# Retention stage: the score mask ahead of the rotary addition on VectorE, the decayed keys behind the gate on ScalarE

### What does this kernel compute?

```python
qkv = hidden_states @ W_qkv
q, k = rotary(q), rotary(k)
retention = (q @ k.T) * dk ** (-0.5) * decay_mask    # masked scores
out = retention @ v
normed = (out - mean(out)) * rsqrt(var(out) + eps)
gate = silu(hidden_states @ W_g)
proj_out = gate * normed @ W_proj
```

### What does the change do?

VectorE multiplies the scores of chunk `it-1` by the decay mask right after the rotary products of chunk `it`, ahead of their addition and of the residual addition. ScalarE makes the decayed keys of chunk `it` after the gate of chunk `it` and the copy of the transposed gated values of chunk `it-3`, not ahead of both. No instruction is added or taken away.

```diff
--- before.py
+++ after.py
@@ -1505,6 +1505,14 @@
                 e.tensor_mul(h4(rb)[:, :, 1, :], h4(pq)[:, :, 0, :],
                              h4(tb[:, 512:1024])[:, :, 1, :]).then_inc(
                                  ve.sem, ve.mark(("rb", it)))
+            if ok(j):
+                e.wait_ge(pe.sem, pe[("SC", j)])
+                if j >= 2:
+                    e.wait_ge(pe.sem, pe[("AV", j - 2)])
+                e.tensor_mul(sc[j % 2], K.ps[4][:, 0:256],
+                             Dm[:, pj_ * 256:(pj_ + 1) * 256]).then_inc(
+                                 ve.sem, ve.mark(("sc", j)))
+            if ok(it):
                 if it >= 2:
                     e.wait_ge(pe.sem, pe[("T", it - 2)])
                     e.wait_ge(se.sem, se[("kd", it - 2, 1)])
@@ -1513,12 +1521,6 @@
             if ok(it - 4):
                 xadd(it - 4, 1)
             if ok(j):
-                e.wait_ge(pe.sem, pe[("SC", j)])
-                if j >= 2:
-                    e.wait_ge(pe.sem, pe[("AV", j - 2)])
-                e.tensor_mul(sc[j % 2], K.ps[4][:, 0:256],
-                             Dm[:, pj_ * 256:(pj_ + 1) * 256]).then_inc(
-                                 ve.sem, ve.mark(("sc", j)))
                 e.wait_ge(pe.sem, pe[("ST", j)])
                 if j:
                     e.wait_ge(se.sem, se[("Sb", j - 1)])
@@ -1600,12 +1602,6 @@
                 if it >= 2:
                     e.wait_ge(pe.sem, pe[("ST", it - 2)])
                 e.copy(vv[it % 2], K.ps[BK[("v", it)]]).then_inc(se.sem, se.mark(("v", it)))
-                e.wait_ge(ve.sem, ve[("rot", it)])
-                for h in range(2):
-                    e.activation(kd[it % 2][:, h * 128:(h + 1) * 128],
-                                 qk[it % 2][:, 256 + h * 128:384 + h * 128], AF.Copy,
-                                 scale=kdec[:, 2 * p + h:2 * p + h + 1]).then_inc(
-                                     se.sem, se.mark(("kd", it, h)))
             if ok(it):
                 e.wait_ge(pe.sem, pe[("g", it)])
                 if it >= 2:
@@ -1616,6 +1612,13 @@
                 if i >= 2:
                     e.wait_ge(pe.sem, pe[("PJ", i - 2, 1)])
                 e.copy(gT[i % 2], K.psb[3][:, 512:1024]).then_inc(se.sem, se.mark(("gT", i)))
+            if ok(it):
+                e.wait_ge(ve.sem, ve[("rot", it)])
+                for h in range(2):
+                    e.activation(kd[it % 2][:, h * 128:(h + 1) * 128],
+                                 qk[it % 2][:, 256 + h * 128:384 + h * 128], AF.Copy,
+                                 scale=kdec[:, 2 * p + h:2 * p + h + 1]).then_inc(
+                                     se.sem, se.mark(("kd", it, h)))
             if ok(j):
                 e.wait_ge(ve.sem, ve[("S", j, 1)])
                 if j:
```

### What does the profiler show before the change?

One profiled execution on the slowest core, in us unless ns is written; L12 is line 12 of the kernel. 1 busy time (PEld: TensorE's weight loads), 2 busy tenths in 40 slices (PEclk: granted clock), 3 DMA queues, 4 the chain that ended last, 5 costly groups with the idle time before them and its releaser, 6 DMA issues. The chain is left out here.

```text
span 2983.7 us, 51975 instructions; the slowest of 8 cores (2950.6 to 2983.7 us)
## 1 busy us (share of the span) xinstructions
PE 2492.6 (84%) x13834; PEld 1190.6 (40%) x13834; DVE 1520.6 (51%) x2932; ACT 900.6 (30%) x1966; POOL 368.3 (12%) x1052
## 2 busy tenths in 40 slices
PE   6579999999989788777665668878788779999998
PEld 6445544554444323233221234434344423334343
DVE  4344433442334145555443647767677776357543
ACT  2132433433333200000000435545455535203510
POOL 3200000000000000000001113323233300011001
PEclk9989999999999888988877889999999989999999
DMA  8984846865774499999997462342523364256332
GB/s 263 226 192 132 168 104 144 168 126 134 149 138 104 120 178 199 197 174 181 184 230 260 95 146 78 90 117 79 128 86 104 128 224 136 78 170 212 120 124 96
DMA packets 130111, 445.99 MB, mean 149 GB/s; under 512 B 16340, under 2 KB 22100, under 8 KB 108712
## 3 DMA queue, kind: packets, MB, share of 16 engines
q0 software_dynamic: 33152, 194.79, 34.8%
q1 hardware_dynamic: 93240, 235.28, 24.8%
q10 hardware_dynamic: 3456, 12.58, 1.3%
HBM read 530.42 MB, written 71.57 MB: 202 GB/s over the span
## 5 line engine op out<-in xcount | busy, mean ns | idle before, releaser
L542 PE MATMUL psum<-mix_w,mix_hr 128*128 x1472 | 381.6, 406 | 122.4 <-DMA mix_w<-w2l 80.0
L542 PE MATMUL psum<-mix_w,mix_xgT 128*128 x1472 | 352.5, 382 | 21.6 <-DMA mix_w<-w1l 19.9
L1121 DVE TENSOR_TENSOR mix_acc<-mix_acc,psum 128x512 f32<-128x512 f32 x322 | 221.5, 688 | 218.8 <-PE psum L542 217.9
L542 PEld LDWEIGHTS psum<-mix_w,mix_hr 128*128 128x128 bf16 x1472 | 146.1, 102 | 344.9 <-issue 247.1
L1068 DVE COPY mix_hst<-psum 128x512 bf16<-128x512 bf16 x184 | 78.2, 425 | 380.8 <-PE psum L900 380.1
L1744 PE MATMUL psum<-xn,l1ffn_wq 128*128 128x512 bf16 x1024 | 236.1, 384 | 11.0 <-DVE l1ffn_wq L1816 11.0
L1775 PE MATMUL psum<-l1ffn_wq,l1ffn_h_g 128*128 128x512 bf16 x1024 | 232.1, 380 | 0.4 <-DVE l1ffn_s1s L1889 0.2
L1207 ACT ACTIVATE mix_h<-psum 128x512 bf16<-128x512 f32 x184 | 109.9, 597 | 317.9 <-PE psum L931 313.3
L542 PEld LDWEIGHTS psum<-mix_w,mix_xgT 128*128 128x128 bf16 x1472 | 137.4, 98 | 159.0 <-issue 29.6
L1166 ACT ACTIVATE mix_P<-psum,mix_nm 128x384 bf16<-128x384 f32 (+2 forms) x256 | 141.8, 559 | 165.4 <-DVE mix_nm L1036 127.9
L1239 ACT ACT_TABLE_LOAD x1 | 1.3, 1283 | 575.9 <-DVE mix_mv L1142 575.9
(11 more groups left out here) (241 smaller groups left out, 3843.4 us busy)
## 6 DMA issues: line engine op xcount, KB each, us to landing
mix_w<-w1l POOLq DMA_DIRECT2D x64, 1024.0 KB, 33.3
mix_w<-w2l POOLq DMA_DIRECT2D x64, 1024.0 KB, 23.8
l1ffn_wf<-wfl SPq DMA_DIRECT2D x64, 512.0 KB, 4.6
l1ffn_wf<-wpl SPq DMA_DIRECT2D x64, 512.0 KB, 4.0
mix_hr<-h_sc SPq DMA_DIRECT2D x88, 256.0 KB, 33.8
h_sc<-mix_hst SPq DMA_DIRECT2D x40, 512.0 KB, 2.6
mix_xg<-xnT_sc SPq DMA_DIRECT2D x16, 1024.0 KB, 14.9
l1attn_tab<-rot SPq DMA_DIRECT2D x64, 256.0 KB, 3.9
```

The costliest lines, as they stand in the source:

```text
L542: it = self.e.matmul(out, lhsT, ap, **kw)
L1121: e.tensor_add(a, a, ps).then_inc(ve.sem, ve.mark(("acc", s, u)))
```

### How long did it take before?

| what | value |
|---|---|
| time, median of 3 runs | 2993.97 us (2986.42 to 2996.95) |
| time of the profiled execution | 2985.29 us |
| span of its slowest core (core 3) | 2983.7 us |
| granted TensorE clock, mean of that core | 0.939 of full speed |
| TensorE busy, share of the span | 84% |
| first and last masking of scores (64 in all) | 1732.4 and 2386.0 us |
| TensorE busy, matmuls, clock in 1800 to 1900 us | 84.09 us, 490, 1.00 |
| the same in 1900 to 2000 us | 75.88 us, 434, 0.95 |
| the same in 2000 to 2100 us | 82.64 us, 478, 1.00 |
| share of the DMA engines busy in these three stretches | 0.25, 0.45, 0.26 |
| VectorE idle before the state update, each round | 1.63 us |
| AV starts in three rounds that follow one another | 1803.05, 1812.91, 1822.80 us |

### Faster or slower?

Change in run time: -2.3%.

The changed kernel takes 2924.22 us (median of 3 runs, 2920.84 to 2924.87), against 2993.97 us before. The ratio is 0.9769, with a 95% interval from 0.9738 to 0.98: faster by 69.75 us. The profiled execution's slowest core is core 1, span 2919.3 us. The mean granted clock is about what it was (0.935 on that core, 0.939 on core 3 before). In some executions the cores of one half of the chip run at a lower clock, whatever the kernel; the ratios and intervals here leave those out, while the median times of the experiments count every execution.

A forecast was written before the change was run, and what follows sets the result against it. The masked scores were taken to hold TensorE's attention-value product, then ScalarE's gate and gated copy to limit the round at about 8.85 us; 54 rounds x 1.0 us = 54 us, so 2994 - 54 = 2940 us, range 2908 to 2964 us.

The forecast's parts named there:

- the masked scores are the product's last input: Retention stage, TensorE: the attention-value product waits for the masked scores, done 0.57 us before it, and for no gate of its round.
- the whole 0.57 us: Gap between the masked scores' end at 1812.34 and the attention-value product's start, within TensorE's 1.58 us idle time.
- The next limit: ScalarE's gate and gated copy: output projection starts 1.0 us earlier, 0.27 us after the copy; round about 8.85 us.
- its work was put at 8.23 us: VectorE's work per round without its 1.63 us wait, leaving slack of half a microsecond in the new round.
- I count 54 rounds with the gain: Of the retention stage's 64 rounds, 54 gain 1.0 us each, 54 us; transfers slow stretches where weights arrive.
- the strongest way to no gain: Faster rounds meet table transfers sooner, weight bursts grow by the gain; with longer handover after gated copy, near 2992 us.

### Why was the prediction right, and where it was off?

The prediction was 2940 us, with a range of 2908 to 2964 us, and 0.94 for faster by over 0.3%. The time was 2924.22 us against 2993.97: 69.75 us less, where 54 us were forecast.

**Main cause: the mask came too late for TensorE.** Before, VectorE did the rotary addition and a residual addition (0.69 us each) ahead of masking the scores, and in nearly every one of the 64 rounds TensorE stood idle for some 1.6 us ahead of the attention-value product, which takes the masked scores. Moving the mask alone cut the round from 9.86 to 9.07 us and the stage by 47.9 us. The prediction said that the masked scores are the product's last input, and read this from the program against the profile, whose bracket named ScalarE's gate. With the decayed keys alone moved the gate came 0.67 us earlier and the product did not, and the bracket then named the keys. With only the order of TensorE's waits changed, so that the mask's came last, the product started 0.14 us after the mask's end instead of 0.57 us, and the bracket named it. So 0.43 us of the idle time lay in waits behind the mask's and not in the mask itself; the prediction took the whole 0.57 us as it stood, which cost its sum nothing, since the product no longer waits for the mask.

**The next limit was named and sized rightly.** The forecast was that the product would start with the end of the transposes ahead of it or 0.08 us later, and that the output projection would wait for gate and gated copy on ScalarE, a round of about 8.85 us with a handover of 0.27 us. Measured: 8.88 us and 0.26 us, with the product right behind the transposes. Nor is VectorE the limit: its work was put at 8.23 us, and in most rounds it stood idle for the 0.65 us that are left. Putting the gated copy ahead of the gate shortened that loop and brought the round to 8.61 us, so it was this loop that set it.

**The second half of the change pays only with the first.** Moving the decayed keys behind the gate changed the stage (first to last mask, mean of the cores) by +0.6 us by itself and by -13.3 us (605.6 to 592.3 us) on top of the moved mask. With the mask moved and the keys left ahead of the gate, rotary addition, keys, gate and copy follow one another up to the output projection, and the round is 9.07 us.

**The term that was too small: "I count 54 rounds with the gain".** The prediction took ten rounds off, because in stretches with arriving weights fewer matmuls fit (434 against 490 in 100 us) because of transfers. But such a stretch is not made of slow rounds. It has one long stall, in which VectorE waits for the rotary tables, and the rounds around it run at the full rate, but for the one right behind it (10.57 us before, 9.95 us after). Timelines of VectorE, first of the kernel before, then of the one after:

```profile
1937.31 0.69 DVE L1501 TENSOR_TENSOR l1attn_ra<-psum,l1attn_tab 128x512 f32<-128x512 f32 x1
1957.48 0.69 DVE L1501 TENSOR_TENSOR l1attn_ra<-psum,l1attn_tab 128x512 f32<-128x512 f32 x1 [10.41 <-DMA l1attn_tab<-rot]
```

```profile
1914.34 0.69 DVE L1501 TENSOR_TENSOR l1attn_ra<-psum,l1attn_tab 128x512 f32<-128x512 f32 x1
1933.74 0.69 DVE L1501 TENSOR_TENSOR l1attn_ra<-psum,l1attn_tab 128x512 f32<-128x512 f32 x1 [10.63 <-DMA l1attn_tab<-rot]
```

One wait of 10.41 us before and of 10.63 us after. All waits for tables together take 35.4 us before and 32.6 us after on the slowest cores, in 4 rounds each, and 34.6 and 35.2 us in the mean of the eight cores. That transfers are behind them is likely and not tested: the DMA engines' busy share is 1.00 to 1.04 from 1940 to 1956 us before, and a table, which takes 3.9 us from issue to landing in the median, takes up to 38.6 us. So the stalls neither ate the gain nor grew, which is also what became of the strongest way to no gain that was named, that the bursts would grow by what was gained. With 63 rounds between first and last mask and 0.98 us gained in each, 61.7 us are expected, and 61.2 us were measured.

**The rest of the miss is not shown to be the change's.** 69.75 less 61.2 leaves 8.6 us. The ratio's interval allows any gain from 59.9 to 78.4 us, so 61.2 us lies inside it. The three executions of the kernel before scatter from 2986.42 to 2996.95 us, and in the comparison with the experiments, with 13 of them, its median was 2985.79 us, 61.6 us above the changed kernel's 2924.22 us. The profiled executions took 2985.29 and 2920.84 us, 64.45 us apart. In them the first mask comes at 1719.0 us before and 1711.6 us after in the mean of the cores (1709.4 to 1713.0 us in the four experiments), with the same code ahead of it; but on the slowest cores, which set the time, it comes at 1732.4 and 1730.7 us, so this doesn't account for the 8.6 us either. Why the kernel before was slower by some 8 us in the first comparison is open.

### What carries over to other kernels?

Where an engine works in program order and another stands idle for one of its results, look at what is done ahead of that result but needed later; here moving one mask ahead of two additions was worth 0.79 us a round, and the second reordering began to pay only once the first had moved the limit to it. Trust the list of waits in the program over the releaser that the profile names: of several inputs it names the one that ended last, even one that isn't an input. A lower rate of work in a stretch can be one long stall; count rounds at full rate before taking them off the gain.

### What did the runs show of the hardware?

**TensorE pays for waits that have long been fulfilled.** With the wait for the mask first and four others behind it, the attention-value product came 0.57 us after the mask's end; with it last, 0.14 us. That is 24.1 us of the stage for a different order of the same five waits. The kernel before holds two more points by itself: the first chunk of a pair of heads has no wait for the state, so three waits stand behind the mask's, and the very first round has two. Start, duration, engine, line, operation, count, idle before, of mask and product in the first and in the 17th round:

```profile
1732.36 0.42 DVE L1519 TENSOR_TENSOR l1attn_sc<-psum,l1attn_Dm 128x256 bf16<-128x256 f32 x1
1733.14 0.38 PE L1449 MATMUL psum<-l1attn_v,l1attn_sc 128*128 128x256 bf16 x2 [2.51 <-ACT l1attn_kd L1605]
...
1901.12 0.42 DVE L1519 TENSOR_TENSOR l1attn_sc<-psum,l1attn_Dm 128x256 bf16<-128x256 f32 x1
1902.00 0.38 PE L1449 MATMUL psum<-l1attn_v,l1attn_sc 128*128 128x256 bf16 x2 [1.83 <-ACT l1attn_g L1613]
```

The product starts 0.36 us after the mask's end with two waits behind, 0.46 us with three (in the 33rd and 49th round too), 0.57 us with four (in most such rounds; 0.60 to 0.74 us in the rest, for which I have no reason), and 0.14 us with none: 0.11 us for each wait. The output projection, which has one wait behind that for the gated copy, starts 0.25 to 0.26 us after the copy's end, which fits, though that input comes from ScalarE. The Trainium skill, Perfetto Trace Analysis, section "Identifying Dependency Chains", says that an instruction that waits on several engines may have semaphore instructions of its own ahead of it for the additional conditions; that agrees with this measurement, and the page gives no time for them.

**A stall costs more than its wait, because TensorE's granted clock falls in it.** In the stall of the kernel before, TensorE was idle for 11.97 us:

```profile
1961.41 0.37 PE L1449 MATMUL psum<-l1attn_v,l1attn_sc 128*128 128x256 bf16 x1 [11.97 <-ACT l1attn_gT L1618]
1962.64 1.83 PE L1386 MATMUL psum<-l1attn_wp,l1attn_gT 128*128 128x512 bf16 x4
```

The granted clock was 1.00 of full speed from 1948 to 1952 us and 0.50, the 1.2 GHz level, from 1956 to 1964 us. Four matmuls of the output projection took 1.83 us there, and 1.03 us in the rounds at full clock, which it was back at (0.97) from 1964 to 1968 us. The kernel after has the same (0.50 from 1934 to 1938 us), so this is no part of the difference between the two.
